# The first dispatch phase of a soft-MoE stage in two runs of 256 slots, with eight of its sixteen maxima moved among the steps

## What was changed

Phase 0 now has two runs of eight steps, one for each half of its 512 slots. Such a step handles two tiles of tokens with 256 slots each, which fill the two halves of a bank. The first run needs only the maxima of its 256 slots, so eight stand ahead of the first logits; the other eight come two per step in steps 0 to 3, their `turn` at step 4 and their `row` at step 5. The maxima of phase 1, spread over steps 1 to 11 before, now stand in steps 5 to 11. The first logits wait for one group of `xT` each instead of for all four.

```diff
+        QUARTERS, PAIR = 2, 2
+        SPLIT = STEPS // NP // QUARTERS
+        WIDTH = 512 // PAIR
+        ROWS = NP + QUARTERS - 1
...
         def max_unit(p, k):
 
-            return k * 11 // OPS + (1 if p == 1 else 0)
+            return CHUNKS + 1 + k * 7 // OPS if p == 1 else k * 11 // OPS
 
         def max_ops(n):
 
             p, u = n // TILES + 1, n % TILES
-            return [(p, k) for k in range(OPS) if p < NP and max_unit(p, k) == u]
+            second = [(0, OPS // QUARTERS + 2 * n + k) for k in range(2)] if n < CHUNKS else []
+            return second + [(p, k) for k in range(OPS) if p < NP and max_unit(p, k) == u]
...
+        def parts(n):
+
+            p, t = n // TILES, n % TILES
+            if p:
+                h = PHASES[p][1]
+                return [(t, slice(0, 512), slice(h * 512, (h + 1) * 512), slice(0, 512))]
+            quarter = n // SPLIT
+            cols = slice(quarter * WIDTH, (quarter + 1) * WIDTH)
+            return [(PAIR * (n % SPLIT) + i, slice(i * WIDTH, (i + 1) * WIDTH), cols, cols) for i in range(PAIR)]
...
                 if n < BANKS:
-                    pe.wait_ge(tokens.xT_ready, tokens.HALF)
+                    pe.wait_ge(tokens.xT_ready, n + 1)
...
-                nc.tensor.matmul(bank[:, :], xT[:, 0, tok], c.seD[:, b, sl], start=True, stop=False)
-                nc.tensor.matmul(bank[:, :], xT[:, 0, tok], c.selD[:, sl], start=False, stop=False)
-                nc.tensor.matmul(bank[:, :], xT[:, 1, tok], c.seD[:, b, sl], start=False, stop=True).then_inc(logits, 1)
+                for tile, cols, sl, into in parts(n):
+                    tok = slice(b * SEQ + tile * P, b * SEQ + (tile + 1) * P)
+                    nc.tensor.matmul(bank[:, cols], xT[:, 0, tok], c.seD[:, b, sl], start=True, stop=False)
+                    nc.tensor.matmul(bank[:, cols], xT[:, 0, tok], c.selD[:, sl], start=False, stop=False)
+                    last = nc.tensor.matmul(bank[:, cols], xT[:, 1, tok], c.seD[:, b, sl], start=False, stop=True)
+                last.then_inc(logits, 1)
...
-            for k in range(OPS):
+            for k in range(OPS // QUARTERS):
                 max_logit(0, k)
                 keep_busy(2)
             turn(0)
...
+                if n == CHUNKS:
+                    turn(0, 1)
                 for p, k in max_ops(n):
                     max_logit(p, k)
...
+                if n == CHUNKS + 1:
+                    row(0, 1)
```

More of the change, by code:

```diff
@@ L710, in max_unit, with max_pair, row_number, slot_blocks @@
         def max_unit(p, k):
-            return k * 11 // OPS + (1 if p == 1 else 0)
+            return CHUNKS + 1 + k * 7 // OPS if p == 1 else k * 11 // OPS
         def max_ops(n):
             p, u = n // TILES + 1, n % TILES
-            return [(p, k) for k in range(OPS) if p < NP and max_unit(p, k) == u]
+            second = [(0, OPS // QUARTERS + 2 * n + k) for k in range(2)] if n < CHUNKS else []
+            return second + [(p, k) for k in range(OPS) if p < NP and max_unit(p, k) == u]
+        def max_pair(p, k):
+            if p:
+                return k // CHUNKS, k % CHUNKS
+            quarter, u = k // (OPS // QUARTERS), k % (OPS // QUARTERS)
+            return u // 2, 2 * quarter + u % 2
+        def row_number(p, quarter=0):
+            return p + QUARTERS if p else quarter + 1
+        def slot_blocks(p, quarter):
+            return range(CHUNKS) if p else range(2 * quarter, 2 * quarter + 2)
+        def parts(n):
+            p, t = n // TILES, n % TILES
+            if p:
+                h = PHASES[p][1]
[3 more added lines that the diff above has]
+            return [(PAIR * (n % SPLIT) + i, slice(i * WIDTH, (i + 1) * WIDTH), cols, cols) for i in range(PAIR)]
         TOKEN_TURN = STEPS - 6
@@ L738, in logit @@
                 if n < BANKS:
-                    pe.wait_ge(tokens.xT_ready, tokens.HALF)
+                    pe.wait_ge(tokens.xT_ready, n + 1)
                 else:
                     wait_bank_read(pe, n - BANKS)
-                if t == 0:
-                    pe.wait_ge(row_ready, p + 1)
+                if p == 0 and n % SPLIT == 0:
+                    pe.wait_ge(row_ready, row_number(0, n // SPLIT))
+                if p and t == 0:
+                    pe.wait_ge(row_ready, row_number(p))
                     pe.wait_ge(tokens.xT_ready, (b + 1) * tokens.HALF)
-                tok, sl = slice(b * SEQ + t * P, b * SEQ + (t + 1) * P), slice(h * 512, (h + 1) * 512)
-                nc.tensor.matmul(bank[:, :], xT[:, 0, tok], c.seD[:, b, sl], start=True, stop=False)
-                nc.tensor.matmul(bank[:, :], xT[:, 0, tok], c.selD[:, sl], start=False, stop=False)
-                nc.tensor.matmul(bank[:, :], xT[:, 1, tok], c.seD[:, b, sl], start=False, stop=True).then_inc(logits, 1)
+                for tile, cols, sl, into in parts(n):
[4 more added lines that the diff above has]
+                last.then_inc(logits, 1)
             def max_logit(p, k):
                 b, h = PHASES[p]
-                i, c4, j = OPS * p + k, k // CHUNKS, k % CHUNKS
-                if k % CHUNKS == 0:
-                    pe.wait_ge(tokens.xT_hi, b * tokens.HALF + c4 + 1)
+                i, (c4, j) = OPS * p + k, max_pair(p, k)
+                pe.wait_ge(tokens.xT_hi, b * tokens.HALF + c4 + 1)
                 wait(pe, maxed, i - 1)
-                if k < 2:
-                    wait(pe, row_ready, p)
+                if p and k < 2:
+                    pe.wait_ge(row_ready, row_number(p) - 1)
+                if p == 0 and OPS // QUARTERS <= k < OPS // QUARTERS + 2:
+                    pe.wait_ge(row_ready, row_number(0, 0))
                 nc.tensor.matmul(MB[i % 2][:, :], c.seZ[:, (CHUNKS * h + j) * P:(CHUNKS * h + j + 1) * P],
@@ L764, in token_max @@
                 if u < 2:
-                    pe.wait_ge(row_ready, NP)
+                    pe.wait_ge(row_ready, ROWS)
                 nc.tensor.matmul(MB[i % 2][:, :], xT[:, 0, s * P:(s + 1) * P], c.seh[:, h * 512:(h + 1) * 512],
@@ L770, in token_turn @@
                 pe.wait_ge(id16_ready, 1)
-                pe.wait_ge(peak_ready, NP + 1)
+                pe.wait_ge(peak_ready, ROWS + 1)
                 for s in range(CHUNKS):
@@ L780, in keep_busy, with turn @@
                     nc.tensor.matmul(AG[1][:, 0:2 * P], c.seh[:, 0:P], c.seh[:, 0:2 * P], start=True, stop=True)
-            def turn(p):
-                pe.wait_ge(peak_ready, p + 1)
-                for j in range(CHUNKS):
+            def turn(p, quarter=0):
+                pe.wait_ge(peak_ready, row_number(p, quarter))
+                for j in slot_blocks(p, quarter):
                     last = nc.tensor.matmul(MB[0][0:1, j * P:(j + 1) * P], nmx[:, j:j + 1], c.ident[:, :],
@@ L794, in collect @@
                     wait(pe, slots_low, p - 1)
-                if t % tokens.G == 0 and h == 0:
-                    pe.wait_ge(tokens.xh_ready, b * tokens.HALF + t // tokens.G + 1)
                 if p == 1 and t == 0:
@@ L799, in collect @@
                 pe.wait_ge(exp_hi, n + 1)
-                tile = b * TILES + t
-                nc.tensor.matmul(out[:, :], xh[:, tile, 0, :], eh[:, r, :], start=(t == 0), stop=False)
-                nc.tensor.matmul(out[:, :], xh[:, tile, 1, :], eh[:, r, :], start=False, stop=False)
+                begin, end = (n % SPLIT == 0, n % SPLIT == SPLIT - 1) if p == 0 else (t == 0, t == TILES - 1)
+                pieces = parts(n)
+                for i, (token, cols, sl, into) in enumerate(pieces):
+                    if token % tokens.G == 0 and h == 0:
+                        pe.wait_ge(tokens.xh_ready, b * tokens.HALF + token // tokens.G + 1)
+                    tile = b * TILES + token
+                    nc.tensor.matmul(out[:, into], xh[:, tile, 0, :], eh[:, r, cols], start=begin and i == 0, stop=False)
+                    nc.tensor.matmul(out[:, into], xh[:, tile, 1, :], eh[:, r, cols], start=False, stop=False)
                 wait_low(pe, n)
-                nc.tensor.matmul(out[:, :], xh[:, tile, 0, :], el[:, r, :], start=False, stop=(t == TILES - 1))\
-                    .then_inc(summed, 1)
+                for i, (token, cols, sl, into) in enumerate(pieces):
+                    last = nc.tensor.matmul(out[:, into], xh[:, b * TILES + token, 0, :], el[:, r, cols], start=False,
+                                            stop=end and i == len(pieces) - 1)
+                last.then_inc(summed, 1)
             def total(p):
@@ L864, in banks_free @@
                 if j == 0:
-                    pe.wait_ge(row_ready, NP + 1)
+                    pe.wait_ge(row_ready, ROWS + 1)
                 if j < 2:
@@ L891, in peak @@
             def peak(p, k):
-                i, c4, j = OPS * p + k, k // CHUNKS, k % CHUNKS
+                i, (c4, j) = OPS * p + k, max_pair(p, k)
                 dve.wait_ge(max_logits, i + 1)
```

(19 more changed lines are left out.)

## The computation

```python
def _L0_ffn_ref(x, ...):
    x = _layernorm(x, norm_g, norm_b)
    se = _layernorm(slot_embeds, slot_g, slot_b) * scale
    logits = jnp.einsum('bnd,esd->bnes', x, se)
    dispatch = jax.nn.softmax(logits, axis=1)
    combine = jax.nn.softmax(logits.reshape(B, N, -1), axis=-1)
    slots = jnp.einsum('bnd,bnes->besd', x, dispatch)
    ...
    return jnp.einsum('bns,bso->bno', combine, eout)
x = x + _L0_ffn_ref(_layernorm(x, axis=-1), ...)
```

## Baseline

| What | Value |
|---|---|
| Median time of 3 runs | 904.42 us (904.27 to 904.45) |
| The profiled execution's own time | 907.4 us |
| Its span in the profile | 905.7 us |
| TensorE busy | 827.3 us (91%) |
| VectorE busy | 651.4 us (72%) |
| ScalarE busy | 605.1 us (67%) |
| GpSimd busy | 451.6 us (50%) |
| Maxima of dispatch on VectorE (line 894), both MoE stages | 128 of 684 ns, 82.8 us |

### Its profile

How to read it: one execution, slowest core, us unless ns; L and a number is a source line. 1 busy time by engine, 2 the same in 40 slices (tenths; PEclk the granted TensorE clock), 3 DMA queues, 4 the chain that set the end, 5 groups by cost and what they waited for, 6 DMA issues and landing times. The chain is left out here.

```text
span 905.7 us, 17909 instructions
## 1 busy us (share of the span) xinstructions
PE 827.3 (91%) x5851; PEld 535.8 (59%) x5851; DVE 651.4 (72%) x1556; ACT 605.1 (67%) x1324; POOL 451.6 (50%) x380
## 2 busy tenths in 40 slices
PE   4598999998789999989998999998789999989998
PEld 4476777777334444856666566665434444766665
DVE  6569777764866665678885499999766665678774
ACT  3666677774357767888887555443357667888887
POOL 3467888886762222422222589988662212322222
PEclk7889999998899999999999799999799999999999
DMA  6101111110000000000000000000000000000001
GB/s 153 36 19 34 37 35 35 35 35 18 1 1 0 2 1 1 2 1 1 2 1 2 0 2 0 0 0 0 1 0 1 1 1 1 2 2 25 25 18 31
DMA packets 22238, 12.76 MB, mean 14 GB/s; under 512 B 3300, under 2 KB 22168, under 8 KB 22168
## 3 DMA queue, kind: packets, MB, share of 16 engines
q1 hardware_dynamic: 17608, 10.28, 4.0%
q10 hardware_dynamic: 4560, 1.58, 0.8%
HBM read 9.76 MB, written 2.10 MB: 13 GB/s over the span
## 5 line engine op out<-in xcount | busy, mean ns | idle before, releaser
L630 POOL TENSOR_TENSOR moe_el<-moe_e,moe_eh 128x512 f16<-128x512 f32 x42 | 48.6, 1156 | 158.4 <-ACT moe_e L614 158.4
L1040 POOL TENSOR_TENSOR moe_el<-moe_e,moe_eh 128x512 f16<-128x512 f32 x42 | 48.5, 1154 | 154.6 <-ACT moe_e L985 154.6
L894 DVE TENSOR_REDUCE moe_mx<-moe_M 128x1 f32<-128x512 f32 x128 | 82.8, 684 | 35.3 <-PE moe_M L758 35.3
L611 ACT ACTIVATE moe_eh<-moe_L,sc 128x512 f16<-128x512 f32 x128 | 87.9, 687 | 27.0 <-PE moe_L L491 25.8
L982 ACT ACTIVATE moe_eh<-moe_L 128x512 f16<-128x512 f32 x128 | 76.3, 596 | 33.6 <-PE moe_L L748 33.6
L558 DVE TENSOR_REDUCE moe_comb_mx<-moe_M 128x1 f32<-128x512 f32 x112 | 75.6, 683 | 13.9 <-PE moe_M L466 13.9
L912 DVE TENSOR_TENSOR moe_el<-moe_L,moe_eh 128x512 f16<-128x512 f32 x86 | 58.2, 682 | 30.7 <-ACT moe_L L988 30.7
L2028 PE MATMUL att_CUM<-att_kv,upto 128*128 128x360 f32 (+1 forms) x192 | 79.1, 508 | 1.2 <-POOL att_kv L2110 0.3
L2110 POOL TENSOR_TENSOR att_kv<-att_qk,att_vx 128x1152 f32<-128x1152 f32 x32 | 69.5, 2173 | 21.1 <-DVE att_qk L2137 18.9
L546 DVE TENSOR_TENSOR moe_el<-moe_L,moe_eh 128x512 f16<-128x512 f32 x86 | 59.1, 687 | 28.5 <-ACT moe_L L618 28.3
L618 ACT ACTIVATE moe_L<-moe_L,sc 128x512 f32<-128x512 f32 x86 | 56.9, 662 | 2.8
(11 more groups left out here) (369 smaller groups left out, 2575.5 us busy)
## 6 DMA issues: line engine op xcount, KB each, us to landing
ssm_ew<-in_Wg SPq DMA_DIRECT2D x16, 128.0 KB, 2.0
ssm_ew<-in_Wu SPq DMA_DIRECT2D x16, 128.0 KB, 2.2
ssm_ew<-in_Wd SPq DMA_DIRECT2D x16, 128.0 KB, 2.2
out<-x_res SPq DMA_DIRECT2D x16, 128.0 KB, 1.8
x_res<-in_x_dram ACTq DMA_DIRECT2D x4, 256.0 KB, 6.4
x_res<-in_x_dram SPq DMA_DIRECT2D x4, 256.0 KB, 5.9
se_nat<-in_slot_embeds ACTq DMA_DIRECT2D x1, 512.0 KB, 11.3
front_wp_nat<-in_in_proj_w SPq DMA_DIRECT2D x1, 384.0 KB, 9.2
```

The costliest lines, as they stand in the source:

```text
L611: nc.scalar.activation(self.eh[:, r, :], bank[:, :], ACT.Exp, bias=c.sc[:, k:k + 1]).then_inc(self.exp_hi, 1)
L894: last = nc.vector.tensor_reduce(mx[:, j, c4:c4 + 1], MB[i % 2][:, :], AX.X, ALU.max).then_inc(maxed, 1)
```

## Timing with the edit

| | before | changed |
|---|---|---|
| Median | 904.43 us (904.27 to 904.99) | 909.86 us (909.44 to 910.35) |
| Span of the profiled execution | 905.7 us | 907.7 us |
| First MoE stage, own length | 267.0 us | 269.8 us |
| Second MoE stage, own length | 266.2 us | 269.4 us |
| Sum of the two stages | 533.2 us | 539.2 us |

A forecast was written before the change was run, and what follows sets the result against it. It took GpSimd to bound step 2 and VectorE's load to price the crowded steps. Per stage 1.9 gained and 0.4 earlier against 2.9 lost: 0.5 us slower, twice 1 us, so 905.4 us, range 901.3 to 909.3.

The forecast's parts named there:

- head start: Ahead of the first logits, each MoE stage: eight fewer row maxima start a step further down some 5.6 us earlier.
- GpSimd holds step 2: Step 2's low half: GpSimd, busy up to 255.95, can start it at most from 256.37 to 255.95, ending at 257.1.
- TensorE would idle about 3 us and might lose its clock: Before 257, ahead of step 2's low half: half the clock at the restart would cost up to 2 us per stage.
- The crowded steps take about 2.3 us each: Next phase's maxima, eleven steps into seven: steps with two and three maxima take about 2.3 us instead of 1.96.
- The 1.2: Behind step 2's low half: two more maxima, 0.61 us each on VectorE, cost 1.2 us per stage.
- The 2.4: Seven crowded steps, each 0.35 us longer, cost 2.4 us per stage.
- the total of 2.9: Loss per stage behind step 2's low half, from two more maxima and seven crowded steps: 2.9 us after some overlap.
- The strongest way to the other side: Crowded steps take no longer than TensorE's own work; each stage keeps 2 us, 900.5 us; chance of faster 0.28.

## Review

### Why the prediction missed

The main cause of the measured outcome (909.86 us against 904.43) is that work was packed behind a point that could not move. In each of the two MoE stages three things add up. First, the head start of 6.1 us shrinks to 2.2, because step 2 needs its low half (the fp16 rest of its weights) from GpSimd, which normalises and splits tokens without a gap until 25.2 us after the stage's start. Second, while TensorE waits 3.37 us for it, its granted clock falls to 0.50, and steps 3 and 4 take 5.3 us instead of 3.9 (5.0 in the second stage); with dummy products in that wait alone the kernel took 907.07 us. Third, the sixteen row maxima of the next phase stand in seven steps, three of them in each of two steps, and steps 5 to 11 take 17.1 us instead of 13.8. That last term, 3.4 us a stage, is the largest. Two waits of 1.66 us stand in it, where the waits of these steps were 0.93 us together before. With the maxima two by two in eight steps, these seven took 15.0 us; with the dummy products as well, the kernel took 903.87 us, level with the kernel before.

Point by point:

- **GpSimd holds step 2.** The prediction said that GpSimd can't start step 2's low half more than 0.4 us earlier, and that 1.7 to 2.3 us of the head start remain. Measured: between 0.4 and 0.5 us earlier in the stage, and 2.2 us remain. Right.
- **TensorE would idle about 3 us and might lose its clock.** It idled 3.37 us and lost it. The mechanism was right, but the prediction left it out of the sum, as a danger of up to 2 us a stage. This is the first step that failed: a term of 1.5 us in the first stage and 1.2 in the second stood outside the sum, which came to 0.5 slower a stage, and with it the forecast of 905.4 would have been about 908. The Trainium skill, page "TensorE: Matmul & The Clock Gate", section "What's actually happening", says that the clock follows how busy TensorE has been recently, between 1.2 and 2.4 GHz. The trace agrees: 0.63 us busy of 4, then 0.50. The same section says that the stretch over which this is judged is free-running, not reset when the kernel starts, so that the point of the change varies. The traces fit that: an idle time of 3.37 us lost the clock in the changed kernel, and one of 3.43 us kept it in the kernel whose two steps of three had been moved.
- **The crowded steps take about 2.3 us each.** Seven of them took 17.1 us, 2.4 each, against 13.8 for the same seven before. The prediction priced them by VectorE's load: 0.35 us more for each of the seven steps, 2.4 in all, and 1.2 apart for two more maxima, together set at 2.9 for some overlap. This is the second step that failed, in its mechanism more than in its size. The 1.2 cost nothing that can be seen: with the clock kept, steps 3 and 4 took 3.8 us against 3.9 before. The 2.4 were 3.4. So the total of 2.9 lay near the measured 3.3 because two errors went opposite ways, which is luck. And VectorE is not full in the seven steps of the changed kernel, 75% busy (row below: length, then busy us of PE, PEld, DVE, ACT, POOL, and the clock). Steps of two maxima took 1.74 us each where nothing else was in them, steps of three 4.2. The kernel has two banks for maxima and TensorE works in order, so a third maximum in one step makes the products, the exponentials and GpSimd behind it wait. Moving three maxima in the kernel before, so that two steps had three, cost 3.4 us in time (907.86 against 904.42) with not one maximum more.

```profile
258.60:275.70 17.10, 13.78 (x110) 10.52 (x108) 12.87 (x21) 10.78 (x21) 6.88 (x7) 1.00 0.01 1
```

- **Where the threes stand doesn't matter.** That they met the transposed groups was the first theory after the result. With the threes moved to other steps the kernel took 910.02 us, and the seven steps 17.2 us as before, so that theory was wrong.
- **The strongest way to the other side**, crowded steps as short as TensorE's own work, did not come about.

Two things are open. The growth from 13.8 to 15.0 us in steps 5 to 11 that stays with two maxima in each was not tested alone. There are 14 maxima there against 10. At 0.215 us of TensorE for each of these products, as the traces show, four more are 0.9 us (an estimate), and TensorE's waits grew by 0.2 us, from 0.93 to 1.14; that leaves 0.1. And that GpSimd sets step 2 is read from the wait in the trace, not shown by a kernel of its own: giving the low half its place ahead of the fifth group's split, which takes 1.8 us just before it, was not tried.

### What to carry to other kernels

Before work is taken out ahead of a loop, look for the engine with the latest free time that an early step needs: the head start ends there, and the engines that arrive early stand idle. Price the idle time of TensorE as a term of the sum and not as a danger, since the products behind it may run at half the clock. When work is moved into a loop, count the pieces in each step against the number of buffers: with two buffers, and an engine that works in order, a third piece in a step can cost far more than its own time: here two such steps cost 2.1 us a stage, and a product of this kind takes TensorE 0.215 us.

### What the hardware showed that was not expected

Idle times of nearly the same length ended differently: after 3.37 us the granted clock fell to 0.50 for more than 3 us, after 3.43 us, ahead of the same instructions, it stayed at 1.00. In the second stages of the same two kernels it was 3.36 and 3.42 us, with the same outcomes. Halving the width of a product did not cost array time: products of 256 columns started every 0.11 us (240.40, then 240.51), those of 512 every 0.215 us (250.38, then 250.59), in both cases with a weight load for each. The two last stores, the same in all kernels, were issued over 2.19 us in one profile and over 1.20 in seven. And the layer ahead of the first MoE stage, the same in all kernels, ended between 226.4 and 231.2 us in single executions, a spread nearly as large as the effect under study, so the stages had to be compared by their own lengths.
